# First edge phase of a graph network in steps of 16 tiles instead of 8, with two gather buffers instead of three

**Profiler page.** How to read it: one execution, slowest core, us unless ns; L and a number is a source line. 1 busy time by engine, 2 the same in 40 slices (tenths; PEclk the granted TensorE clock), 3 DMA queues, 4 the chain that set the end, 5 groups by cost and what they waited for, 6 DMA issues and landing times.

```text
span 2738.9 us, 44245 instructions
## 1 busy us (share of the span) xinstructions
PE 1710.1 (62%) x9388; PEld 1241.5 (45%) x9389; DVE 1866.9 (68%) x7817; ACT 1093.6 (40%) x3476; POOL 1615.5 (59%) x1586
## 2 busy tenths in 40 slices
PE   3466666666666613208887507878878777874191
PEld 2255455554544412105555405556565555664061
DVE  8888887887877786792222427778877778786351
ACT  3143444444433311121212007777776777771020
POOL 0455565655555588887777766656556566620425
PEclk7788887888887856656778657889898989895596
DMA  4223332333347640001000133323333335842253
GB/s 115 80 72 81 84 85 74 85 80 79 79 81 75 66 109 2 2 2 3 3 2 2 3 86 96 89 77 95 84 86 82 84 89 82 84 42 62 74 166 117
DMA packets 164195, 189.03 MB, mean 69 GB/s; under 512 B 89142, under 2 KB 130592, under 8 KB 163961
## 3 DMA queue, kind: packets, MB, share of 16 engines
q0 software_dynamic: 66816, 141.22, 26.0%
q1 hardware_dynamic: 83702, 31.43, 4.8%
q10 hardware_dynamic: 13444, 13.93, 1.6%
HBM read 156.49 MB, written 28.88 MB: 68 GB/s over the span
## 4 chain that ended last, share of the span: by engine, by line
DVE 29%; PE 28%; issue 22%; POOL 8%; DMA 7%; DVEq 4%; ACT 1%; SPq 0%; POOLq 0%; ACTq 0%
POOL work L614 6%; PE bank L756 6%; PE bank L792 5%; DVE work L1685 5%; PE bank L937 4%; DMA work<-table_gnn,work 3%; PE bank L900 2%; DVE acc_all L1695 2%; DVE bank L1542 2%; PE bank L970 1%; DMA work<-edges_by_dst 1%; PE bank L1027 1%; DMA x_rows<-in_x_dram 1%; PE bank L1019 1%; PE bank L827 1%
## 5 line engine op out<-in xcount | busy, mean ns | idle before, releaser
L614 POOL DMA_INDIRECT work<-table_gnn,work x496 | 493.8, 996 | 448.4 <-PE bank L792 212.6
L599 POOL DMA_INDIRECT edges_by_src<-stage_pay,stage_pos x400 | 534.3, 1336 | 121.9 <-issue 115.8
L1685 DVE TENSOR_REDUCE work<-bank 125x4 f32<-125x512 f32 x496 | 305.1, 680 | 119.8 <-PE bank L840 119.6
L792 PE MATMUL bank<-work 128*125 128x257 f32 x992 | 301.3, 470 | 99.6 <-DVE work L1621 99.6
L1093 ACT ACTIVATE work<-bank 128x1 f32<-128x1 f32 (+5 forms) x675 | 160.8, 280 | 441.6 <-PE bank L884 149.1
L775 PE MATMUL bank<-acc_all,work 125*128 x992 | 222.3, 323 | 159.1 <-DVE work L1542 151.4
L792 PEld LDWEIGHTS bank<-work 128*125 128x125 f32 x992 | 229.7, 238 | 169.0 <-DVE work L1621 122.4
L638 POOL DMA_INDIRECT rows<-table_gnn,work x176 | 176.4, 1002 | 135.1 <-PE bank L756 67.7
L1542 DVE CUSTOM_DVE_ANT_0 bank<-work,bank 128x256 f32<-128x256 f32 x496 | 209.5, 423 | 48.2 <-DMA work<-table_gnn,work 40.4
L836 PE MATMUL bank<-work,ident_n 125*125 125x512 bf16 x496 | 205.4, 414 | 36.8 <-DVE work L1685 36.8
L638 POOL DMA_INDIRECT tmp_all<-table_gnn,work x160 | 160.5, 1003 | 95.1 <-issue 50.4
(11 more groups left out here) (488 smaller groups left out, 4048.6 us busy)
## 6 DMA issues: line engine op xcount, KB each, us to landing
work<-table_gnn,work POOLq DMA_INDIRECT x656
x_by_expert<-work ACTq DMA_DIRECT2D x1, 7168.0 KB, 27.0
tmp_all<-x_by_expert SPq DMA_DIRECT2D x14, 512.0 KB, 4.9
y_by_expert<-work SPq DMA_DIRECT2D x14, 512.0 KB, 3.2
edges_by_src<-stage_pay,stage_pos POOLq DMA_INDIRECT x400, 2.6
table_gnn<-rows ACTq DMA_DIRECT2D x1, 3295.9 KB
table_gnn<-rows ACTq DMA_DIRECT2D x1, 3137.2 KB
x_rows<-in_x_dram SPq DMA_DIRECT2D x1, 3125.0 KB
```

The source lines that it names most:

```text
L599: pool.indirect_dma_start(out=buckets[which], out_offset=bass.IndirectOffsetOnAxis(ap=stage_pos[par][:, c:c + 1], axis=0), in_=stage_pay[p ...
L614: pool.indirect_dma_start(out=far0[slot][:, j, 0:S0], out_offset=None, in_=table0, in_offset=bass.IndirectOffsetOnAxis(ap=ebuf0[slot].bitc ...
L792: mm = pe.matmul(bank[6 + k][0:BN, 0:S0], hot_w[:, j, :], far0[slot][:, j, 0:S0], start=(jj == 0), stop=(jj == SUB - 1))
L1685: dve.tensor_reduce(tile_max[slot % 2][:, j, :], bank[(slot * T1 + j) % 3][0:BN, :].rearrange("p (h e) -> p h e", h=H), AX.X, ALU.max).the ...
```

**Old kernel.**

- time, median of 3 runs: 2736.81 us (2734.01 to 2742.2)
- profiled execution: its own time: 2740.64 us
- its span: 2738.9 us
- busy: VectorE (DVE): 1866.9 us, 68%
- busy: TensorE (PE): 1710.1 us, 62%
- busy: GpSimd (POOL): 1615.5 us, 59%
- busy: ScalarE (ACT): 1093.6 us, 40%
- mean granted TensorE clock, share of full speed: 0.783

**Computes.**

```python
# x: [3125, 256], edge_index: [2, 50000], edge_weight: [50000]; c = 1
def mobius_add(x, y, c):
    x2, y2 = (_sqnorm(x), _sqnorm(y))
    xy = jnp.sum(x * y, axis=-1, keepdims=True)
    num = (1.0 + 2.0 * c * xy + c * y2) * x + (1.0 - c * x2) * y
    den = 1.0 + 2.0 * c * xy + c * c * x2 * y2
    return num / jnp.maximum(den, MIN_NORM)
def logmap(p, base, c):
    sub = mobius_add(-base, p, c)
    sn = _norm(sub)
    sc = jnp.sqrt(c)
    return 2.0 / (sc * _lam(base, c)) * _artanh(sc * sn) * sub / sn
src, dst = (edge_index[0], edge_index[1])
msg = logmap(x[src], x[dst], c) * edge_weight[:, None]
agg = jax.ops.segment_sum(msg, dst, num_segments=N)     # then expmap, a dense map, bias, relu
...
x = x + _L0_gnn_ref(_layernorm(x), ...)
x = x + _L0_ffn_ref(_layernorm(x), ...)                 # 4 experts, 2 chosen
x = x + _L1_gnn_ref(_layernorm(x), ...)                 # attention over the same edges, by src
x = x + _L1_ffn_ref(_layernorm(x), ...)                 # 32 experts, 1 chosen
```

**Patch.** IPH, the items of a step, goes from 2 to 4 in the first edge phase (the second had 4 already, so names with a 1 are merged), so T, the tiles of a step, goes from 8 to 16 and there are 31 steps instead of 62. Far rows have two buffers of 16 tiles instead of three of 8. The gather of a buffer waits for the sums one item at a time, and each half of a buffer has its own landing semaphore. Masks are built, turned and copied in halves of 8 tiles; they lie in another tile now, and the distances are bf16. In the chain VectorE does four of the next step's dots; the other twelve and the four additions of this step's sums, formerly put off into the next chain, follow behind the mask products. TensorE interleaves the sums with the next step's near tiles.

```diff
-IPH = 2
+IPH = 4
 T = SUB * IPH
-NI = -(-((E + NB * (G - 1)) // G) // (2 * IPH)) * 2 * IPH
+HALF = T // 2
+NI = -(-(E + NB * (G - 1)) // (G * IPH)) * IPH
 PACK = 32
 NH = NI // IPH
-IPH1 = 4
-T1 = SUB * IPH1
-NH1 = NI // IPH1
...
-LAP0 = 4
-TURNS0 = (NH - 4) // (3 * LAP0)
-TURNS1 = (NH1 - 4) // 6
-
-
-def edge_steps1(engine, body, *counts):
-
-    body(0, 0, lambda k: k // 3, NH1 - 1)
-    with engine.Fori(0, TURNS1) as it:
+TURNS = (NH - 4) // 6
+
+
+def edge_steps(engine, body, *counts):
+
+    body(0, 0, lambda k, by=3: k // by, NH - 1)
+    with engine.Fori(0, TURNS) as it:
         for c, per in counts:
             c.enter(it, per)
         for u in range(1, 7):
-            body(it * 6 + u, u % 6, lambda k, u=u: it * 2 + (u + k) // 3, 4)
+            body(it * 6 + u, u % 6, lambda k, by=3, u=u: it * (6 // by) + (u + k) // by, 4)
     for c, per in counts:
-        c.leave(TURNS1, per)
-    for n in range(1 + 6 * TURNS1, NH1):
-        body(n, n % 6, lambda k, n=n: (n + k) // 3, NH1 - 1 - n)
-
-
-def edge_steps(engine, body, *counts):
-
-
-
-    body(0, 0, lambda k: k // 3, NH - 1)
-    with engine.Fori(0, TURNS0) as it:
-        for c, per in counts:
-            c.enter(it, per)
-        for u in range(1, 3 * LAP0 + 1):
-            body(it * (3 * LAP0) + u, u % 3, lambda k, u=u: it * LAP0 + (u + k) // 3, 4)
-    for c, per in counts:
-        c.leave(TURNS0, per)
-    for n in range(1 + 3 * LAP0 * TURNS0, NH):
-        body(n, n % 3, lambda k, n=n: (n + k) // 3, NH - 1 - n)
+        c.leave(TURNS, per)
+    for n in range(1 + 6 * TURNS, NH):
+        body(n, n % 6, lambda k, by=3, n=n: (n + k) // by, NH - 1 - n)
 
 
...
-        far0 = [cut(T * SP).rearrange("p (j f) -> p j f", f=SP) for _ in range(3)]
+        far0 = [cut(T * SP).rearrange("p (j f) -> p j f", f=SP) for _ in range(2)]
         hot_w = cut(T * BN).rearrange("p (j n) -> p j n", n=BN)
-        hot_e0 = [cut(T * BN // 2, 128, BF16).rearrange("p (j n) -> p j n", n=BN) for _ in range(3)]
-        distance0 = cut(T * BN).rearrange("p (j n) -> p j n", n=BN)
-        hot_n0 = [cut(T * 64, BN, BF16) for _ in range(3)]
-        ebuf0 = [cut(T * 4) for _ in range(3)]
-        local0 = [cut(T) for _ in range(3)]
-        es = [cut(T) for _ in range(16)]
-        nd = [cut(T) for _ in range(3)]
-        gram = [cut(T) for _ in range(3)]
+        hot_n0 = [cut(T * 64, BN, BF16) for _ in range(2)]
+        distance0 = cut(HALF * BN // 2, 128, BF16).rearrange("p (j n) -> p j n", n=BN)
+        hot_e0 = [tmp_all[:, NB * SP // 2 + i * T * BN // 2:NB * SP // 2 + (i + 1) * T * BN // 2].bitcast(BF16)
+                  .rearrange("p (j n) -> p j n", n=BN) for i in range(3)]
+        small = sb("small", [128, 37 * T])
+        es = [small[:, i * T:(i + 1) * T] for i in range(16)]
+        ebuf0 = [small[:, (16 + 4 * i) * T:(20 + 4 * i) * T] for i in range(3)]
+        local0, nd, gram = ([small[:, (28 + 3 * q + i) * T:(29 + 3 * q + i) * T] for i in range(3)] for q in range(3))
...
             def gather0():
 
                 pool.wait_ge(S["table0_written"], 16)
+                pool.wait_ge(S["pos_ready"], 2)
 
                 def slot_rows(slot, landed, free=None):
-                    pool.wait_ge(S[f"ebuf0_{slot}"], landed)
-                    if free is not None:
-                        pool.wait_ge(S["sum_mm"], free)
-                    take_wait()
-                    for j in range(T):
-                        pool.indirect_dma_start(
-                            out=far0[slot][:, j, 0:S0], out_offset=None, in_=table0,
-                            in_offset=bass.IndirectOffsetOnAxis(ap=ebuf0[slot].bitcast(I32)[:, j * 4:j * 4 + 1], axis=0))\
-                            .then_inc(S[f"got0_{slot}"], 16)
-
-                for n in range(3):
+                    pool.wait_ge(S[f"ebuf0_{slot % 3}"], landed)
+                    for k in range(IPH):
+                        if free is not None:
+                            pool.wait_ge(S["sum_mm"], free + (k + 1))
+                        take_wait()
+                        for j in range(k * SUB, (k + 1) * SUB):
+                            pool.indirect_dma_start(
+                                out=far0[slot % 2][:, j, 0:S0], out_offset=None, in_=table0,
+                                in_offset=bass.IndirectOffsetOnAxis(ap=ebuf0[slot % 3].bitcast(I32)[:, j * 4:j * 4 + 1], axis=0))\
+                                .then_inc(S[f"got0_{slot % 2 * 2 + j // HALF}"], 16)
+
+                for n in range(2):
                     slot_rows(n, 16 * IPH)
-                with pool.Fori(1, NH // 3) as it:
-                    for slot in range(3):
-                        slot_rows(slot, it * (16 * IPH) + 16 * IPH, (it * 3 + slot - 2) * 2)
-                for n in range(NH // 3 * 3, NH):
-                    slot_rows(n % 3, 16 * IPH * (n // 3 + 1), (n - 2) * 2)
+                with pool.Fori(0, (NH - 2) // 6) as it:
+                    for u in range(6):
+                        slot_rows(u + 2, it * (32 * IPH) + ((u + 2) // 3 + 1) * (16 * IPH), (it * 6 + u) * IPH)
+                for n in range(2 + (NH - 2) // 6 * 6, NH):
+                    slot_rows(n, 16 * IPH * (n // 3 + 1), (n - 2) * IPH)
 
...
-            def turn0(n, slot):
-
-                pe.wait_ge(S["hot_e_ready"], n + 1)
-                pe.wait_ge(S["hot_n_ready"], n + 1)
-                for j in range(T):
-                    mm = pe.transpose(bank[0][:, :].bitcast(BF16)[0:BN, j * 128:(j + 1) * 128], hot_e0[slot][:, j, :],
-                                      ident_b[:, :])
+            def turn0(n, slot, half):
+
+                pe.wait_ge(S["hot_e_ready"], n * 2 + (half + 1))
+                pe.wait_ge(S["hot_n_ready"], n * 2 + (half + 1))
+                for j in range(HALF):
+                    mm = pe.transpose(bank[0][:, :].bitcast(BF16)[0:BN, j * 128:(j + 1) * 128],
+                                      hot_e0[slot % 3][:, half * HALF + j, :], ident_b[:, :])
                 mm.then_inc(S["turned"], 1)
 
...
-            def item_regs(which, n):
-                return unpacked(pe, pe.value_load(item_pair[which][0:1, bass.ds(n, 1)], min_val=0, max_val=PACK * NB - PACK + NB - 1))
-
-
-            def near_rows(n, slot, tiles, first=False):
-
-                blocks = item_regs(0, n)
-                if tiles[0] == 0:
-                    pe.wait_ge(S["hot_n_ready"], n + 1 + 1)
+            def block_regs(n):
+
+                quad = pe.value_load(item_quad[0][0:1, bass.ds(n, 1)], min_val=0, max_val=(NB - 1) * (PACK ** 4 - 1) // (PACK - 1))
+                return [pe.snap(quad // PACK ** k % PACK if k else quad % PACK).with_bounds(min_val=0, max_val=NB - 1)
+                        for k in range(IPH)]
+
+            def near_rows(n, slot, tiles, blocks, first=False):
+
                 for j in tiles:
+                    if j % HALF == 0:
+                        pe.wait_ge(S["hot_n_ready"], n * 2 + (j // HALF + 2))
                     if j == 0 and not first:
                         pe.wait_ge(S["dot_read"], n * T)
                     elif j >= 5:
                         pe.wait_ge(S["dot_read"], n * T + (j - 4))
                     for q in range(3):
-                        mm = pe.matmul(bank[1 + j % 5][:, 0:S0], hot_n0[slot][:, j * 128:(j + 1) * 128],
+                        mm = pe.matmul(bank[1 + j % 5][:, 0:S0], hot_n0[slot % 2][:, j * 128:(j + 1) * 128],
                                        parts0[q][:, bass.ds(blocks[j // SUB] * SP, S0)], start=(q == 0), stop=(q == 2))
                     mm.then_inc(S["dot_mm"], 1)
 
-            FIRST_ROWS, LAST_ROWS = range(5), range(5, T)
+            def sums0(n, slot, k):
+
+                pe.wait_ge(S["hot_w_ready"], n * IPH + (k + 1))
+                pe.wait_ge(S["sum_read"], n * IPH + (k + 1))
+                for jj in range(SUB):
+                    j = k * SUB + jj
+                    mm = pe.matmul(bank[6 + k % 2][0:BN, 0:S0], hot_w[:, j, :], far0[slot % 2][:, j, 0:S0],
+                                   start=(jj == 0), stop=(jj == SUB - 1))
+                mm.then_inc(S["sum_mm"], 1)
 
             def edges0(n, slot, lap, left):
+
+                blocks = block_regs(n + 1) if left >= 1 else None
+
+                def near(tiles):
+                    if left >= 1:
+                        near_rows(n + 1, slot + 1, tiles, blocks)
+
+                near(range(0, 9))
                 if left >= 2:
-                    turn0(n + 2, (slot + 2) % 3)
-                if left >= 1:
-                    near_rows(n + 1, (slot + 1) % 3, LAST_ROWS)
+                    turn0(n + 2, slot + 2, 0)
+                sums0(n, slot, 0)
+                sums0(n, slot, 1)
+                near(range(9, 12))
+                sums0(n, slot, 2)
+                near(range(12, 14))
+                sums0(n, slot, 3)
+                near(range(14, T))
                 if left >= 2:
-                    near_rows(n + 2, (slot + 2) % 3, FIRST_ROWS)
```

(219 more changed lines are left out.)

89 lines of the change are left out of this document (40 added, 49 removed).

**Predicted.** It took a loop through three engines (chain, sums, gather buffer, dots) to bound the first edge phase. Sum: 2737 - 66 (thirty steps) + 19 (later start, stalls) = 2690 us, 8 times in 10 between 2655 and 2738.

**After the run.** The kernel now needs 2.9% less time.

The changed kernel takes 2659.5 us (median of four runs, 2653.7 to 2662.6) against 2736.4 us (now also four): a ratio of 0.971, interval 0.969 to 0.973, so 77 us less. The profiled execution spans 2651.9 us, 87 less than that of before.

A forecast was written before the change was run, and what follows sets the result against it.

The forecast's parts named there:

- half the chains: VectorE, first edge phase: the change halves the number of coefficient chains; 16 tiles fall from 27.2 to about 25 us.
- The loop through three engines: First edge phase before: chain frees sums, sums free the gather's buffer, next chain waits for dots; 13.6 us per 8 tiles.
- The chain hardly costs more for being twice as wide: VectorE's chain with four dots, no addition: about 9.5 us, a little more for double width; 9.5 to 10.5.
- TensorE's path behind the first product: Twice 5.3 us of sums and seven near tiles at 0.33, together 13 us; last dots 1.2, product 0.7.
- thirty savings of 2.2 us: First edge phase: thirty steps of 16 tiles save 2.2 us each, 66 us.
- a later start: First chain waits for 16 gathered tiles instead of 8, 8 to 10 us later.
- stalls: First edge phase: 10 us allowed where near norms come late behind the half masks.
- The prediction's rival: Dots, norms, near tiles behind products wait in turns: 3 us idle a step, period 28, time 2765 us; slower: chance 0.15.
- What is saved passes on: Scatter (949.6 to 1604.3 us) starts when gathers end; the second edge phase needs its result, so the saving passes on.
- The gather had time to spare: Gather needs 16 times 1.25 = 20 us, starts when the first four are summed, has some 5 us to spare.

**Why the prediction was right, and too small.**

The forecast was 2690 us, 47 us faster than before; the kernel took 2659.5 us, 77 faster. The direction was right, and so was what makes the gain, half the chains. What the prediction said of the old kernel's limit was right only in small part, and four terms of its sum were too cautious.

**Main cause: half the coefficient chains are gone from VectorE.** One chain of some forty dependent short operations now serves 16 tiles instead of 8. VectorE's work for 16 tiles fell from 22.2 to 17.8 us; the period of 16 tiles fell from 27.2 to 24.3 us. The direct test was to run the chain twice a step again in the changed kernel, for 8 tiles each, with the two buffers, their freeing by fours and the half masks kept: 16 tiles then took 30.4 us and the kernel 2847.3 us, 188 more. So the second chain costs this kernel 6.1 us for 16 tiles, of which 5.5 are VectorE's work; that is more than twice the net gain of 2.9. The other 3.2 us are what this kernel with two chains takes above the old one, which has as many. Of these, 1.1 are busy time (23.3 against 22.2 us, though the whole kernels have almost the same number of VectorE instructions, 7788 and 7817; the old one puts all dots and additions between the links, where they overlap with these, but that this is the reason was not tested) and 2.1 idle time: with two chains VectorE waited 30.9 us in 400 for sums and 17.1 for norms, the old kernel 5.1 for norms and not for sums. How the 3.2 us divide among the placement, the two buffers and the half masks was not measured.

**The loop through three engines: wrong for the most part.** The prediction began with a loop that bounds the old phase: a chain frees the sums, the sums free the buffer that the gather fills, the next chain waits for its dots. In the old kernel VectorE was busy for 326.5 of 400 us and waited for gathered rows for 12.7. Freeing its three buffers by fours, and nothing else, cut that wait to 1.0 us and the time by 18 us, ratio 0.993 (0.991 to 0.995). With the wait gone 16 tiles still took 26.6 us. So, as far as this test shows, the relieved gather is worth a quarter of the 77 us at most, and the old phase was bound mainly by VectorE itself.

**The chain hardly costs more for being twice as wide: right.** The prediction allowed 9.5 to 10.5 us for the wide chain with four dots; the trace shows 10.4. From the list of VectorE's groups, 250 to 650 us of both kernels (count | busy us, mean ns | idle), before first:

```profile
L1594 DVE SCALAR_TENSOR_TENSOR work<-work 128x8 f32<-128x8 f32 x150 | 21.1, 141 | 0.0
L1330 DVE RECIPROCAL work<-work 128x8 f32<-128x8 f32 x90 | 17.5, 195 | 0.0
L1613 DVE TENSOR_TENSOR work<-work 128x8 f32<-128x8 f32 x29 | 4.8, 167 | 1.0
```

```profile
L1589 DVE SCALAR_TENSOR_TENSOR small<-small 128x16 f32<-128x16 f32 x85 | 12.7, 150 | 0.0
L1327 DVE RECIPROCAL small<-small 128x16 f32<-128x16 f32 x51 | 12.8, 251 | 1.2
L1613 DVE TENSOR_TENSOR small<-small 128x16 f32<-128x16 f32 x17 | 3.0, 175 | 0.6
```

A tensor_tensor (a multiplication at 8 and an addition at 16, by chance with one line number) takes 167 ns at 8 and 175 at 16 elements. The Trainium skill, "VectorE: DVE Perf Modes", in its section on the TRN2 errata, gives (N+151)/0.96 ns for an fp32 tensor_tensor addition, exact at 512 and 2048 elements. An estimate by it for 8 and 16 is 166 and 174 ns; the trace agrees within 2 ns.

**TensorE's path behind the first product: right in kind, a little long.** The prediction put 0.7 us for the product, 13 for sums and near tiles and 1.2 for the last dots, 14.9 together; the trace shows 0.7, 12.0 and 0.7, which is 13.4. It had priced the sums of four items as twice the 5.3 us that two items took in the old kernel. Those stand behind a pause of TensorE, and so do the first two items here, which took 6.17 us; but the last two items took 1.90 us each: by then TensorE's granted clock is 1.00 instead of 0.50. The old kernel first (from, to, length, busy times, granted clock), then the changed one in its first and its later sums:

```profile
559.40:561.00 1.60, 1.60 (x5) 1.22 (x5) 0.85 (x6) 1.60 (x7) 0.95 (x1) 0.50 0.31 82
```

```profile
554.00:557.00 3.00, 2.62 (x6) 2.15 (x7) 2.09 (x4) 3.00 (x9) 1.02 (x1) 0.50 0.38 93
561.00:566.00 5.00, 5.00 (x32) 4.17 (x31) 3.08 (x15) 0.77 (x5) 3.35 (x4) 1.00 0.25 66
```

0.50 is 1.2 GHz and 1.00 is 2.4 GHz. With the chain's 10.4 us the step shown takes 23.8 us, where about 25 were forecast.

**The sum: four terms too cautious.** The forecast took thirty savings of 2.2 us, 66 us in all, less 9 for a later start and 10 for stalls: 47. The last product came 92.5 us sooner. The largest miss is the period of 16 tiles, 25 us forecast and 24.3 measured, 21 us over thirty steps. The second is a count: thirty new steps were set against thirty pairs of old ones, but the old phase had 61 steps from first to last product, 829 us, not 60. So even by a period of 25 us the saving was 829 - 750 = 79 us, 13 more than 66. The third is the allowance of 10 us for norms that come late behind the half masks. Those waits exist (2.07 us in the step shown), but TensorE works on through them and VectorE would soon have waited for the sums. The fourth is the later start, put at 8 to 10 us, which was 6.4. Together with the fourth product, which stands 1.2 us further behind the first of its step than the second did, this accounts for the 92.5. The prediction's rival doesn't add up either: 3 us more in each of thirty steps are 90 us, which is 2780 us and not 2765.

**What is saved passes on: right, with a small loss.** The scatter of the other edge order starts when the gathers end and ended 93.3 us sooner, after 1511.0 instead of 1604.3 us. The profiled span is 87 us shorter. In the unchanged second edge phase the reductions of scores ran from 1650.8 to 2449.2 us before, 798.4 us, and from 1555.9 to 2360.1 after, 804.2 us; with the buffers freed otherwise or the chain run twice they took 802.6 to 803.8. So some 6 us went there, for a reason that stays open. The medians differ by 77 us and not by 87 because the profiled execution before was 4.2 us above its kernel's median and the one after 5.8 below.

**The gather had time to spare: right only with the buffers freed item by item, four tiles each, and not to the end.** In the changed kernel VectorE shows no wait for gathered rows in 250 to 650 us. With each buffer freed only when its whole step was summed, it waited 76.5 of 400 us for them, and the kernel took 2807.8 us in one run. Near the end of the phase the changed kernel waits for rows too. Its waits in 650 to 860 us, and the DMA share there, which was 0.35 in 250 to 650 us:

```profile
DVE bank L1536 <- DMA work<-table_gnn,small: 21.1, 7, 6.1
```

```profile
720.00:860.00 140.00, 93.90 (x486) 69.38 (x485) 91.50 (x479) 52.83 (x181) 82.59 (x86) 0.74 0.82 79
```

The DMA engines are busy for 0.82 of the time at 79 GB/s, where they moved 91 GB/s at 0.35. The last six steps took 26.5 us each, the others 23.7. The old kernel's last eleven steps of 8 tiles were slower as well, 14.8 us each instead of 13.3. What slows the gathers there stays open.

**What to carry to other kernels.**

A chain of short dependent operations costs by its number of links, so batch it over more tiles before shortening it, and price the batch by the engine's busy time per unit of work: here 4.4 us less work for 16 tiles brought 2.9 us. Work that filled the gaps between the links loses its place when a chain is dropped, and must find another in which nobody waits. When fewer, larger buffers pay for the batch, free them in pieces: with buffers freed whole the same change was 66 us slower than the kernel before instead of 77 us faster. Count the steps of both kernels from first to last before multiplying a saving. And take the price of matmuls from a stretch with the same TensorE clock: here one pause of TensorE fewer for 16 tiles came with half of the sums at full clock.

**What was not expected of the hardware.**

The reciprocal grew from 195 to 251 ns between 8 and 16 elements a partition, 7 ns an element, while the multiply-add beside it grew from 141 to 150 ns, about 1 ns an element. Six reciprocals stand in a chain, so 0.3 us of it comes from their width alone.

The matmuls of the sums took 6.17 us for two items behind TensorE's pause, most of it at a granted clock of 0.50, and 3.8 us for the next two, at 1.00. In the step shown TensorE then paused for 3.8 us (569.2 to 573.1), and from 573.6 to 577.6 its granted clock was 0.50 again.
